# Attention with stabilised softmax: transposing only the negated row maxima and placing them in the query stacks with four small SBUF to SBUF transfers, instead of transposing the whole stacks a second time

## What was changed

After S1 of a group, MN writes the negated maxima, in high and low parts, into a small tensor `less` of [128, 4 tiles, 4 heads, 2] instead of into the stacks. MT transposes it: four transposes of 128x8 in place of the eight of 128x128 of MA and MD. ScalarE copies the resulting 8x512 once to `less_rows`, and the SyncE queue issues four transfers of 2x512 floats (4 KB each), one for each head, from `less_rows` to rows 48 and 49 of that head's stack in `qp`. S2's first item of the group waits for all four to land. The stack's maximum rows are zeroed once at the start instead of once for each batch. The plan changes with it: in the sliding phase MT stands where MA stood, in the cross phase MN stands in slot 10 and MT in slot 11 (before: 12 or 13, and 14), and S1 runs 6 items ahead of S2 instead of 4 (`LEAD`). The band masks of the sliding phase move into the memory of `x_in`, which is used in the cross phase.

```diff
-         (6, "PV", -1, 3, 0), (6, "MA", 0, 0), (7, "MD", 0, 0), (7, "HQ", 1, 0), (7, "PQ", 1, 0),
+         (6, "PV", -1, 3, 0), (6, "MT", 0, 0), (7, "HQ", 1, 0), (7, "PQ", 1, 0),
...
-         (5, "MA", 0, 1), (5, "TO", -1, 3), (5, "HQ", 1, 2), (5, "PQ", 1, 2), (6, "MD", 0, 1),
+         (5, "MT", 0, 1), (5, "TO", -1, 3), (5, "HQ", 1, 2), (5, "PQ", 1, 2),
...
-         (4, "LN", -1, 3), (4, "MN", 0, 2), (4, "TO", 0, 0), (6, "MA", 0, 2), (6, "MD", 0, 2),
+         (4, "LN", -1, 3), (4, "MN", 0, 2), (4, "TO", 0, 0), (6, "MT", 0, 2),
          (6, "PV", 0, 1, 0), (6, "LN", -1, 4), (7, "LN", -1, 5)],
...
-         (4, "TO", 0, 1), (4, "LN", -1, 15), (4, "FK", 1, 1), (5, "MA", 0, 3), (6, "MD", 0, 3), (6, "FQ", 1, 2),
+         (4, "TO", 0, 1), (4, "LN", -1, 15), (4, "FK", 1, 1), (5, "MT", 0, 3), (6, "FQ", 1, 2),
...
+LEAD = (4, 6)
...
-        steps.append(("S1", b, g, i + 4) if i + 4 < n else ("S1", *coming, i + 4 - n))
+        ahead = i + LEAD[cross]
+        steps.append(("S1", b, g, ahead) if ahead < n else ("S1", *coming, ahead - n))
...
-                    eng.memset(stack[:, :, :, MAX_ROW:MAX_ROW + 2].bitcast(FP32), 0.0)
...
+                elif kind == "MT":
+                    wait_for(pe, max_placed, "max_placed", it, "MN", b, i)
+                    for t in range(T):
+                        last = pe.transpose(bank_r[0:2 * GH, t * P:(t + 1) * P],
+                                            less[:, t].rearrange("p c r -> p (c r)"), ident_r[:])
...
                     if i == 0:
-                        wait_for(pe, act_took, "act_took", it, "MA", b, g)
-                    if i == 2:
-                        wait_for(pe, dve_took, "dve_took", it, "MD", b, g)
+                        wait_times(pe, max_landed[g % 2], it, b, 2 * GH * 16, GH * 16 * (g // 2 + 1))
...
+                elif kind == "MT":
+                    act.activation(less_rows[0:2 * GH, :], bank[0:2 * GH, :], ACT.Copy)\
                        .then_inc(act_took[kind], 1)
...
-                elif kind == "MD":
-                    j = 2 * i + 1
-                    dve.tensor_copy(qp[32:64, 2 * j, :], bank[32:64, :])
-                    dve.tensor_copy(qp[96:P, 2 * j + 1, :], bank[96:P, :]).then_inc(dve_took[kind], 1)
...
+                elif kind == "MT":
+                    g = s[2]
+                    wait_for(sp, act_took, "act_took", it, *s)
+                    for c in range(GH):
+                        row = STACK * (c % 2) + MAX_ROW
+                        sp.dma_start(qp[row:row + 2, GH * g + c, :].bitcast(FP32),
+                                     less_rows[2 * c:2 * c + 2, :].bitcast(FP32))\
+                          .then_inc(max_landed[g % 2], 16)
```

More of the change, by code:

```diff
@@ L133, in slot_steps @@
         steps.append(("S2", *last, i))
-        steps.append(("S1", b, g, i + 4) if i + 4 < n else ("S1", *coming, i + 4 - n))
-        steps += [(kind, b + back, *rest) for when, kind, back, *rest in between if when == i]
+        ahead = i + LEAD[cross]
+        steps.append(("S1", b, g, ahead) if ahead < n else ("S1", *coming, ahead - n))
+        steps += [(kind, b + back, *rest) for when, kind, back, *rest in sorted(between, key=lambda e: e[0]) if when == i]
     return steps
@@ L141, in exists @@
     return 0 <= s[1] < BATCH
-FREES = dict(XT="dve", PQ="act", PK="act", FQ="act", FK="dve", MA="act", MD="dve", TO="dve", TP="dve",
+FREES = dict(XT="dve", PQ="act", PK="act", FQ="act", FK="dve", MT="act", TO="dve", TP="dve",
              OU="dve", RX="act", LG="dve")
@@ L179, in events_of @@
     elif kind == "MN":
-        yield "dve_step", rest
+        yield "max_negated", rest
         yield "max_placed", rest
@@ L228, in attention_buffers @@
         row_max=([2, GH, T], FP32),
+        less=([T, GH, 2], F32R), less_rows=([SEQ], F32R),
         sums=([SEQ], FP32),
@@ L245, in attention_buffers @@
         ident_b=([P], BF16),
-        band=([4, SPAN], BF16),
     )
@@ L249, in attention_buffers @@
             for label, (shape, dt) in shapes.items()}
+    bufs["band"] = bufs["x_in"][:].rearrange("p t d -> p (t d)")[:, 0:4 * SPAN // 2].bitcast(BF16)\
+                               .rearrange("p (n c) -> p n c", c=SPAN)
     bufs["next_q"], bufs["next_kv"] = bufs["rot"][:, 0:C], bufs["yT"][:]
@@ L314, in attention_phase @@
         w_high, band_edges = sem("w_high"), sem("band_edges")
+        max_negated = by_kind("max_negated")
+        max_landed = sem("max_landed_even"), sem("max_landed_odd")
+        less, less_rows = bufs["less"], bufs["less_rows"]
         loaded = bufs["loaded"][cross]
@@ L393, in build_stack @@
                                     key_bias[:, bass.ds(at, T), :].unsqueeze(2).to_broadcast([P, T, HEADS, 2]))
-                if not is_key:
-                    eng.memset(stack[:, :, :, MAX_ROW:MAX_ROW + 2].bitcast(FP32), 0.0)
[L397 to L400, removed]
+                if not is_key and cross:
+                    keep = valid[:, bass.ds(at, T)].unsqueeze(2).unsqueeze(3)
+                    eng.tensor_copy(stack[:, :, :, MASK_ROW:MASK_ROW + 2],
+                                    keep.to_broadcast([P, T, HEADS, 2]))
             source = raw[:, t % 2, int(is_key), :]
@@ L490, in part @@
                     last = product3(bank[:, 0:2 * D], kv_hi, kv_lo, D, 3 * D, i, halves)
[L491 to L500, removed]
+                elif kind == "MT":
[3 more added lines that the diff above has]
+                                            less[:, t].rearrange("p c r -> p (c r)"), ident_r[:])
+                elif kind in ("FQ", "FK"):
+                    if s == ("FQ", 0, 0):
+                        pe.wait_ge(padded, 2)
+                        pe.wait_ge(consts_made, 1)
+                    wait_for(pe, stack_built, "stack_built", it, "PQ" if kind == "FQ" else "PK", b, T - 1)
                     stacks = kx if kind == "FK" else qx
@@ L632, in part @@
                        .then_inc(act_took[kind], 1)
[L633 to L638, removed]
+                elif kind == "FQ":
+                    act.activation(qp[0:64, 2 * i, :], bank[0:64, :], ACT.Copy)
+                    act.activation(qp[64:P, 2 * i + 1, :], bank[64:P, :], ACT.Copy).then_inc(act_took[kind], 1)
+                elif kind == "MT":
+                    act.activation(less_rows[0:2 * GH, :], bank[0:2 * GH, :], ACT.Copy)\
                        .then_inc(act_took[kind], 1)
@@ L774, in part @@
                     wait_for(dve, max_taken, "max_taken", it, "S1", b, g, items * GH - 1)
-                    rows_ = by_head(qx[:, b % 2])[:, :, GH * g:GH * g + GH, MAX_ROW:MAX_ROW + 2]
+                    gb, gg = divmod(GROUPS * b + g - 1, GROUPS)
+                    wait_for(dve, chunk_ready, "chunk_ready", it, "MT", gb, gg)
                     m = row_max[:, g % 2].rearrange("p c t -> p t c").unsqueeze(3)
-                    dve.tensor_scalar(rows_[:, :, :, 0:1], m, -1.0, None, ALU.mult).then_inc(dve_step[kind], 1)
-                    wait_for(dve, dve_step, "dve_step", it, *s)
-                    dve.scalar_tensor_tensor(rows_[:, :, :, 1:2], m, -1.0, rows_[:, :, :, 0:1].bitcast(FP32),
+                    dve.tensor_scalar(less[:, :, :, 0:1], m, -1.0, None, ALU.mult).then_inc(max_negated[kind], 1)
+                    wait_for(dve, max_negated, "max_negated", it, *s)
+                    dve.scalar_tensor_tensor(less[:, :, :, 1:2], m, -1.0, less[:, :, :, 0:1].bitcast(FP32),
                                              ALU.mult, ALU.subtract).then_inc(max_placed[kind], 1)
@@ L827, in _ @@
                 pool.memset(ident[:], 0.0)
-                pool.memset(band[:], 0.0).then_inc(prep_pool, 1)
+                pool.memset(band, 0.0).then_inc(prep_pool, 1)
                 pool.wait_ge(prep_pool, 1)
@@ L834, in _ @@
                         pads = by_head(stack[:, half])
-                        pool.memset(pads[:, :, :, MAX_ROW + 2:STACK].bitcast(FP32), 0.0)
+                        zeros = MAX_ROW if stack is qx else MAX_ROW + 2
+                        pool.memset(pads[:, :, :, zeros:STACK].bitcast(FP32), 0.0)
                     pool.memset(pads[:, :, :, MAX_ROW:MAX_ROW + 2].bitcast(FP32), 1.0)
```

## The computation

```python
# x [8,512,256], 16 heads of 16, 4096 tokens
x = layernorm(x + sliding_window_attention(x))        # window 64, causal band
x = layernorm(x + cross_attention(x, ctx, mask))      # rotary q and k, 512 keys, masked
x = layernorm(x + mixture_of_8_experts(x))            # each token to its argmax expert
# inside both attentions, for each batch and head
scores = q @ k.T / sqrt(16)
attn   = softmax(where(mask, scores, very_negative), axis=-1)
out    = attn @ v
```

## Baseline

| | before |
|---|---|
| three runs | 1604.96, 1609.01, 1617.43 us (median 1609.01) |
| profiled execution, span | 1613.6 us |
| TensorE busy, whole span | 1451.3 us (90%) |
| VectorE, ScalarE, GpSimd busy | 1123.2 (70%), 827.5 (51%), 449.3 us (28%) |
| mean granted TensorE clock | 0.946 |
| MA copies on ScalarE, two for each group | 0.59 us each |
| MD copies on VectorE, two for each group | 0.68 and 0.70 us |
| row maximum of one cross item on VectorE | 0.685 us |
| exponential of one cross item on ScalarE | 0.599 us |
| time of one group of four heads | sliding about 14 us, cross about 21 us |

### Its profile

The page is one execution under the profiler, slowest core; times in us unless marked ns, Lnnn a source line. Parts: engine busy times, 40 slices in busy tenths (PEclk is TensorE's granted clock), DMA queues, the critical chain, the costliest instruction groups (busy, mean ns, idle before and its releaser), DMA issues. The chain is left out here.

```text
span 1613.6 us, 32459 instructions
## 1 busy us (share of the span) xinstructions
PE 1451.3 (90%) x9405; PEld 1021.8 (63%) x9406; DVE 1123.2 (70%) x3420; ACT 827.5 (51%) x1597; POOL 449.3 (28%) x648
## 2 busy tenths in 40 slices
PE   4999899899983799999899989999973799999996
PEld 3888788788863555565556656565532466666764
DVE  5778778778867877878687877878824255555554
ACT  3667567567651477676667766767630111211120
POOL 4221121022003354434252516160001122322331
PEclk9999999999997799999999999999975899999997
DMA  2001101101002100010101010100008501000110
GB/s 80 28 2 41 42 2 41 41 2 41 28 27 66 40 1 1 14 41 11 45 1 53 1 55 1 54 1 27 1 27 287 176 28 31 29 27 28 33 29 10
DMA packets 41811, 60.16 MB, mean 37 GB/s; under 512 B 3405, under 2 KB 30671, under 8 KB 41648
## 3 DMA queue, kind: packets, MB, share of 16 engines
q1 hardware_dynamic: 37904, 48.84, 9.3%
q0 software_dynamic: 3744, 9.31, 1.9%
HBM read 45.56 MB, written 13.50 MB: 37 GB/s over the span
## 5 line engine op out<-in xcount | busy, mean ns | idle before, releaser
L760 DVE TENSOR_REDUCE row_max<-cross_s 128x1 f32<-128x512 f32 x512 | 340.5, 685 | 80.7 <-PE cross_s L542 77.6
L656 ACT ACTIVATE probs<-cross_s 128x512 f32<-128x512 f32 x512 | 292.3, 599 | 136.1 <-PE cross_s L568 129.9
L568 PE MATMUL cross_s<-qp,kp 128*128 128x512 f32 x512 | 235.5, 462 | 14.8 <-issue 5.4
L542 PE MATMUL cross_s<-kp,qp 128*128 128x512 f32 x512 | 215.3, 422 | 14.9 <-DVE row_max L760 14.0
L767 DVE CUSTOM_DVE_ANT_0 slide_s<-slide_s,band 128x192 f32<-128x192 f32 x512 | 173.5, 382 | 72.6 <-PE slide_s L548 69.8
L568 PEld LDWEIGHTS cross_s<-qp,kp 128*128 128x128 f32 x512 | 98.0, 193 | 129.0 <-ACT probs L656 74.5
L396 POOL MEMSET qx<- 128x128 f32 x16 | 3.4, 212 | 589.1 <-ACT raw L631 589.1
L656 ACT ACTIVATE probs<-slide_s 128x384 f32<-128x384 f32 x256 | 124.4, 491 | 75.0 <-PE slide_s L578 72.9
L576 PE MATMUL slide_s<-qp,kp 128*128 128x256 f32 x512 | 149.6, 352 | 8.3 <-issue 7.9
L599 PE MATMUL cross_po<-probs,vx 128*17 128x512 f32 x1024 | 137.2, 609 | 0.0
L578 PE MATMUL slide_s<-band,ident_b 128*128 128x192 bf16 x512 | 130.0, 260 | 0.0
(11 more groups left out here) (228 smaller groups left out, 3039.9 us busy)
## 6 DMA issues: line engine op xcount, KB each, us to landing
x_dram<-y SPq DMA_DIRECT2D x16, 512.0 KB, 3.3
moe_wg<-in_gate_w SPq DMA_DIRECT2D x8, 704.0 KB, 10.0
moe_wu<-in_up_w SPq DMA_DIRECT2D x8, 704.0 KB, 11.2
moe_wd<-in_down_w SPq DMA_DIRECT2D x8, 640.0 KB, 11.4
kv_raw<-in_xT SPq DMA_DIRECT2D x8, 512.0 KB, 4.3
y<-in_x SPq DMA_DIRECT2D x8, 512.0 KB, 4.0
kv_raw<-in_ctxT SPq DMA_DIRECT2D x8, 512.0 KB, 4.1
x_in<-x_dram SPq DMA_DIRECT2D x8, 512.0 KB, 4.8
```

The source lines that it names most:

```text
L542: last = pe.matmul(out, qp[:, h, j * P:(j + 1) * P], kp[:, h // 2, :], start=True, stop=True)
L568: last = pe.matmul(out, kp[:, h // 2, j * P:(j + 1) * P], qp[:, h, :], start=True, stop=True)
L656: act.activation(out, in_, ACT.Exp, scale=SCALE).then_inc(probs_ready[kind], 1)
L760: dve.reduce_max(row_max[:, g % 2, c, j:j + 1], s1[:, i % 2, :], axis=AX.X)\
```

## On the chip

The edit cost 3.0% of the run time.

The kernel with the change takes 1661.56 us (median of 4; 1657.57 to 1664.89) beside 1612.36 us before: ratio 1.0305, 95% interval 1.0272 to 1.0338. It is 3% slower.

What follows compares the result with a forecast made beforehand. TensorE was taken to bound both attention phases. Cross at -16 to -26 us and sliding at +5 to +15 us summed to about -11 us: 1598 us, range 1574 to 1628.

Steps and rivals of the forecast that it cites:

- What bounds the kernel: Both attention phases: TensorE is the bound, busy 193.5 of 200 us in the sliding stretch, 191.2 in the cross stretch.
- What the removed transposes and copies are worth: All 64 groups: four transposes fewer, 0.3 us each group, 19 us; 9.5 us of it gained in the sliding phase.
- The way from the transpose to S2: MT to S2 through copy (0.59 us), queueing (some 0.3) and transfers (estimated 2): 3.3 us in all.
- Which groups stall: Sliding phase: group 0 stalls some 0.4 us, group 2 about 1.7, group 3 0.5 to 2.5; group 1 has room.
- The credit of 8 us for stalls that only replace other waits: Sliding phase: of 28 us of stalls, perhaps 8 us only replaces other waits.
- Stalls as mere waiting time: Sliding phase: stalls counted as about 3.5 us a batch, 28 us, with no clock term.
- The cross phase, -16 to -26 us: Cross phase: transposes saved plus waits shortened by 6 to 16 us over 32 groups; transfers stay hidden.
- The way to the other side: Transfers land 4.5 us or more after MT; sliding loses 35 us net; about 1634 us; slower by over 1%: 0.23.

## Afterwards

### Why the prediction was wrong

The forecast was 1598 us, range 1574 to 1628; the kernel took 1661.56 beside 1612.36. The main cause, shown: in the sliding-window phase TensorE stands at the first S2 item (the second computation of the scores, which needs the maxima) of three of every four groups until the last of four small transfers has landed. With as many transfers running to another target, the maxima left out of S2 and nobody waiting for them, the phase took 420.3 us instead of 490.9, and the kernel 1586.31 beside 1614.7 before the change. The second cause is in the cross-attention phase, which was forecast to gain 16 to 26 us and lost 9.1: the negated maxima (MN) and their transposes (MT) were moved forward to make room for the transfers, and that place alone made the phase 30 us longer.

- **What bounds the kernel: right.** TensorE's list of work is the limit in both attention phases. All engines lost work, and the time rose, because TensorE takes its list in order and stood at an item whose input was still on its way.
- **What the removed transposes and copies are worth: right in direction, too small.** The forecast had 9.5 us of transposes for the sliding phase. Without the waits for landings the phase was 23.7 us shorter than before. From the first transpose of a block to the matmul behind the block took 27.0 us in all before (eight transposes of 128x128 a group, in two blocks; short waits of the matmul behind are in it) and 9.5 then (four of 128x8): 17.5 us. Shorter distances ahead of S2 (12.2 to 9.9 us) and 10.2 us less at the low clock make the rest.
- **The way from the transpose to S2: mis-sized, and this is the step that failed.** It was put at 3.3 us: a copy of 0.59, some 0.3 of queueing, and 2 us for the transfers as if they were one, which add up to 2.9 and not to 3.3. It is 4.63 in group 2, whose wait is the longest on average: 0.44 to the copy, 0.66 to the first issue, 1.83 until the fourth issue starts, 1.71 to S2. The four issues stand one behind the other on one queue, 0.61 us apart. With two transfers instead of four (the maxima of two heads left out) the way was 3.41, and the kernel took 1617.25 beside 1614.7 instead of 49 us more than before. The Trainium skill, "Perfetto Trace Analysis", section DMA Instruction — HWDGE (DVE, Sync), says that the profiled bar of such an instruction covers its descriptors being made and the sequencer's part of the semaphore, and not the data movement; the trace agrees: bars of 0.563 us, and a landing still 1.71 us behind the last bar's start. The kernel before had bars of 0.37 to 0.47 us (medians) for the 512 KB transfers of the two attention phases on this queue, which could have been multiplied by four.
- **Which groups stall: right in kind.** The forecast had stalls of 0.4, 0, 1.7 and 0.5 to 2.5 us in groups 0 to 3. The distances in front of S2, from the matmul ahead of it to the group's first S2 matmul, rose by 1.76, 0.26, 2.69 and 1.25. That the store of the batch delays the transfers of group 3 was seen too: there the way is 5.8 us in four of the eight batches, and longer in three.
- **The credit of 8 us for stalls that only replace other waits: right, but taken from too small a sum.** In two of the eight groups 3 TensorE had waited 4.0 and 4.4 us already before the change; it waits 3.3 and 3.6 there with the change, and 3.1 and 3.4 with nobody waiting for a landing. So some 8 us of stalls do replace other waits. But the forecast left 20 us of new waiting, 28 less 8, and the distances grew by 47.6.
- **Stalls as mere waiting time: a step left out.** At 13 of the 22 longest waits TensorE was at its lower clock within 2 us of the wait's end. In the sliding phase the time at 1.2 GHz went from 23.9 us to 64.9, and a microsecond there lost 0.43: one S2 item with one S1 item took 1.46 us against 0.80. Some 22 us of the 70.6 that the wait costs are this. It was the same on the way back: two transfers saved 25.9 us of waiting and 43.0 of time. The parts add up: 47.6 of waiting and 17.6 of clock, less 17.6 of transposes, is 47.6, and the phase grew by 46.9.
- **The cross phase, -16 to -26 us: wrong in sign, +9.1.** The forecast put the cost of making room for the transfers at nothing. To have the maxima early, MT stands one slot behind MN, and TensorE arrives before VectorE has finished MN: 21.5 us of waits against 1.9. With only that plan and the old transposes the cross phase took 692.3 us against 662.1; with the transposes back in slot 14 it took 665.1. The transfers did not stay hidden either: group 2 still waited for the landing (distance 1.26 us against 0.33 without the wait), and without anybody waiting the phase was 13.1 us shorter. So the place took 30 us, all that became lighter (transposes, copies, zeroing) gave 34 back (692.3 to 658.1), and the landing took 13. Each of these phases is from one profile and good to some 8 us.
- **The way to the other side** was named: transfers that land 4.5 us or more behind MT, every sliding group stalling, 35 us lost there, 10 gained in the cross phase, 1634 us in all. The landing came as late as that, 4.63 us behind MT. But three of four groups stalled and not all, the sliding phase lost 46.9 us, the cross phase lost 9.1 instead of gaining 10, and the kernel took 1661.56. The forecast did not hold this case to be the likely one; its own sum had no term for the four issues.

### What to carry to other kernels

A small transfer on the way of an in-order engine costs the issue of every transfer ahead of it on the queue, and then the landing; count the issues in series, with the bar that the trace shows, and hold the sum against the work that lies between producer and consumer in that engine's list. Where the sum is larger, the difference is paid as waiting, and here some 0.4 us more of clock came with each microsecond of it (22.0 for 49.9). Room made by pulling the producer forward is not free either: look at who has to be ready for it, since a wait moved ahead of the transfer stops the same engine.

### What the runs showed of the hardware

- The issue of a 4 KB transfer (2 partitions of 2 KB, SBUF to SBUF) held the queue for 0.563 us, longer than the 0.38 to 0.41 us (medians) of the 512 KB transfers in the same kernel; the starts were 0.61 us apart. The Trainium skill, "DMA: Bandwidth & Descriptors", section Why a DMA increments its semaphore by 16 and not by 1, says that where a transfer uses fewer than 16 DMA engines, the issuing sequencer itself writes the increments that are missing. If these narrow transfers are such ones, that may be what lengthens their bar; no run here separates it.
- From the start of the last issue to the matmul that waited for it took 1.71 to 1.73 us in the sliding groups 2, with four transfers and with two; in group 0 it was up to 1.81.
- The same work ran at two clocks: 1.46 against 0.80 us for one pair of items, and 11.41 against 9.93 us for a group with 3.41 us at 1.2 GHz in it. A microsecond at the half clock lost 0.43 of its work in this mix, a little less than half.
